# Output projection, second norm and dense layer as one pipeline over groups, and router logits 96 columns wide

**Profiler page.** The page is one execution under the profiler, slowest core; times in us unless marked ns, Lnnn a source line. Parts: engine busy times, 40 slices in busy tenths (PEclk is TensorE's granted clock), DMA queues, the critical chain, the costliest instruction groups (busy, mean ns, idle before and its releaser), DMA issues.

```text
span 996.0 us, 14383 instructions
## 1 busy us (share of the span) xinstructions
PE 656.4 (66%) x4276; PEld 520.2 (52%) x4277; DVE 729.2 (73%) x1705; ACT 519.5 (52%) x1060; POOL 470.0 (47%) x316
## 2 busy tenths in 40 slices
PE   2896314974898767878878787786719992139700
PEld 2776204861343256767767677776515771038700
DVE  5775684537974589999999999998486877844311
ACT  1552001330347889999999999996713331012200
POOL 2000004737400059898988989898071000037474
PEclk9996555996999879999999999999868995559955
DMA  8002001431100213333333333332300002003433
GB/s 198 3 1 65 20 0 26 109 72 53 33 0 6 35 48 102 97 106 97 105 95 104 99 99 104 97 104 77 105 0 1 1 1 85 0 21 98 82 88 85
DMA packets 61912, 62.81 MB, mean 63 GB/s; under 512 B 9092, under 2 KB 42820, under 8 KB 61860
## 3 DMA queue, kind: packets, MB, share of 16 engines
q1 hardware_dynamic: 57316, 52.84, 18.5%
q0 software_dynamic: 4544, 9.32, 4.4%
HBM read 50.46 MB, written 11.67 MB: 62 GB/s over the span
## 4 chain that ended last, share of the span: by engine, by line
DVE 31%; ACT 24%; PE 22%; POOL 8%; issue 8%; DMA 4%; DVEq 1%; ACTq 0%; SPq 0%; POOLq 0%
ACT work L717 12%; DVE work L1145 11%; POOL work L548 5%; ACT wfold L703 5%; DVE work L890 4%; ACT dBuT L703 4%; POOL r_zs L553 3%; PE bank L1557 2%; DMA work<-normed_rows,source 2%; PE decay_ps L1287 2%; PE decay_ps L1440 2%; PE bank L1546 2%; PE bank L1431 1%; DVE work L800 1%; PE decay_ps L1546 1%
## 5 line engine op out<-in xcount | busy, mean ns | idle before, releaser
L1145 DVE TENSOR_TENSOR_SCAN work<-work,decay_ps 128x1024 f32<-128x1024 f32 x128 | 292.1, 2283 | 2.4 <-PE decay_ps L1483 2.4
L564 POOL TENSOR_TENSOR work<-work,C_bc 128x1024 f32<-128x1024 f32 x86 | 205.1, 2385 | 117.4 <-DVE work L1145 117.4
L548 POOL DMA_INDIRECT work<-normed_rows,source x78 | 74.4, 953 | 310.8 <-DVE source L990 286.9
L717 ACT ACTIVATE work<-r_delta,Aneg 128x510 f32<-128x510 f32 x256 | 170.1, 712 | 7.8 <-DVE work L1145 6.3
L1496 PE MATMUL bank<-ident,work 128*128 128x128 f32 x1024 | 133.8, 274 | 2.8 <-POOL work L564 2.7
L1496 PEld LDWEIGHTS bank<-ident,work 128*128 128x128 f32 x1024 | 116.4, 142 | 3.5 <-POOL work L564 3.5
L564 POOL TENSOR_TENSOR work<-work,win_s 128x1024 f32<-128x1024 f32 x42 | 100.3, 2387 | 10.7 <-DVE work L1145 10.7
L1483 PE MATMUL decay_ps<-ident,dBuT 128*128 128x128 f32 x512 | 68.7, 278 | 35.5 <-DVE dBuT L1137 35.1
L1483 PE MATMUL decay_ps<-ident,wfold 128*128 128x128 f32 x512 | 70.2, 281 | 33.1 <-DVE wfold L1137 24.2
L703 ACT ACTIVATE wfold<-duT,B_T 128x256 f32<-128x256 f32 x192 | 82.8, 495 | 0.0
L703 ACT ACTIVATE dBuT<-duT,B_T 128x256 f32<-128x256 f32 x192 | 82.8, 495 | 0.0
(11 more groups left out here) (241 smaller groups left out, 1279.5 us busy)
## 6 DMA issues: line engine op xcount, KB each, us to landing
C_bc<-routed_out SPq DMA_DIRECT2D x86, 256.0 KB, 3.1
win_s<-routed_out SPq DMA_DIRECT2D x42, 256.0 KB, 3.1
routed_out<-work SPq DMA_DIRECT2D x26, 192.0 KB
normed_rows<-r_zs SPq DMA_DIRECT2D x2, 2048.0 KB, 8.8
X<-in_L_attn_a_input_data SPq DMA_DIRECT2D x4, 512.0 KB, 5.9
r_du<-in_L_ffn_W SPq DMA_DIRECT2D x2, 1024.0 KB, 7.0
r_du<-in_L_ffn_W SPq DMA_DIRECT2D x4, 512.0 KB, 8.5
out<-X SPq DMA_DIRECT2D x8, 256.0 KB, 2.3
```

The source lines that it names most:

```text
L548: pool.indirect_dma_start(out=xin[:, i % 2, s, :], out_offset=None, in_=normed_rows, in_offset=bass.IndirectOffsetOnAxis(ap=source[:, k:k ...
L564: pool.tensor_tensor(h[:, m % 4], h[:, m % 4], col(C_bc[m % 3]).broadcast_to([P, NB, G]), ALU.mult).then_inc(c_hC, 1)
L717: last = A(o, d, ACT.Exp, scale=Aneg[:, b, n:n + 1])
L1145: V.tensor_tensor_scan(h[:, m % 4].rearrange("p b t -> p (b t)"), decay[:, m % 2].rearrange("p b t -> p (b t)"), decay_ps[:, m % 2].rearra ...
```

**Starting point.**

- median of 3 runs: 995.11 us (994.89 to 996.78)
- the profiled execution: 998.34 us, span of the trace 996.0 us
- granted TensorE clock, mean: 0.856
- busy: PE / DVE / ACT / POOL: 656.4 / 729.2 / 519.5 / 470.0 us
- largest shares of the chain that ended last: DVE 31%, ACT 24%, PE 22%

**Computes.**

```
x = x + attention(norm(x))
x = x + experts(norm(x))        # router: softmax(norm(x) @ Wg), 8 experts, capacity 512
x = x + layer_b(norm(x))
x = x + experts(norm(x))        # the same weights again

def layer_b(x):                 # x here is n = norm(x) of the layer before
    x = x + mamba(norm(x, g1, b1))                     # ends in y @ w_out
    h = norm(x, g2, b2)
    h = gelu(h @ w_ff1 + b_ff1) @ w_ff2 + b_ff2        # 128 -> 512 -> 128
    return x + h
```

**Modification.** The projection loop, the factor chain over 32 tiles, GpSimd's additions and the dense loop are replaced by one pipeline that is unrolled over groups. On TensorE the projections of groups 0 and 1 stand among the last sums of the recurrence, and later ones two groups ahead of the dense layer. VectorE makes from the projection's PSUM both a (X times rs plus PSUM, into XA) and the new residual (X times rs + 1 plus PSUM, into X) in `mixed`, then takes statistics of a; `finished` adds the second layer's PSUM and the missing shift; one factor chain per period serves both the norm of a for group i and the norm of the tokens for group i - 3 (`factors_of`). ScalarE normalises a (`mixed_rows`) and applies g2 and b2 while copying the transposes. The bias b_ff2 comes in as a matmul of three bf16 parts before the second layer. Projection and token transposes share bank 4. The logits are computed with Wg_s padded by zeros to 96 columns, 8 of which ScalarE copies from one bank into SBUF, per group, in both routers. The dense matrices are loaded during the last group of the recurrence.

```diff
+        logits_s = carve(5248, E, NT)
...
-        yT = wff[:, :, :].rearrange("p a (k d) -> p (a k) d", d=DI)
+        yT = [wff[:, :, :].rearrange("p a (k d) -> p (a k) d", d=DI)] * (NG - 1) + [dBuT1[:, :, :]]
...
+                if g == NG - 1 and n == Y_TURNS[1] + 4:
+                    sp.wait_ge(c_yd, NB * (NG - 1))
+                    sp.dma_start(wff1_s, w_ff1).then_inc(s_ff, 16)
+                    sp.dma_start(wff2_s, w_ff2.rearrange("(c p) d -> p c d", p=P)).then_inc(s_ff, 16)
+            sp.wait_ge(c_uT_ps, NG * GT)
...
-                pool.tensor_tensor(xt, xt, xa, ALU.add).then_inc(d_xa, 1)
...
-                pool.tensor_tensor(xt, xt, col(bff2_s[:, :]).broadcast_to([P, GT, D]), ALU.add).then_inc(d_xa, 1)
+            pool.wait_ge(c_dBu, STEPS)
+            pool.wait_ge(d_x, 1)
...
+            def kept_logits(f, g):
+                act.wait_ge(f.logits, g + 1)
+                A(logits_s[:, :, g * GT:(g + 1) * GT],
+                  bank[7][:, 0:GT * WIDE].rearrange("p (q w) -> p w q", w=WIDE)[:, 0:E, :],
+                  ACT.Copy).then_inc(f.logits_s, 1)
...
                     act.wait_ge(f.turn.ps, g + 1)
                     A(xsT[:, g % 2], bank[g % 4], ACT.Copy).then_inc(f.turn.xT, 1)
+                    if g > 0:
+                        kept_logits(f, g - 1)
+                kept_logits(f, NG - 1)
...
+            act.preload_act_table(ACT.Gelu_apprx_tanh)
+            act.wait_ge(c_dBu, STEPS)
             turned_y(NG - 1)
...
-                        act.wait_ge(c_gated, NB * NG)
...
-                    A(ygs[:, s], xm[:, :, bass.ds(i * (2 * G) + s * G, G)], ACT.Copy).then_inc(p_yg, 1)
...
+            def mixed_rows(g):
+                act.wait_ge(d_factors, g + 1)
...
+                last.then_inc(d_turn.xs, 1)
+            def mixed_turned(g):
+                act.wait_ge(d_turn.ps, g + 1)
+                A(xsT_d, bank[5], ACT.Identity, scale=g2[:, 0:1], bias=b2[:, 0:1]).then_inc(d_turn.xT, 1)
             def hidden(g):
                 for c in range(FFC):
                     act.wait_ge(d_h_ps, g * FFC + (c + 1))
...
+                    A(hT[:, c], bank[HIDDEN_BANK[c]], ACT.Gelu_apprx_tanh, bias=bff1_s[:, c:c + 1]).then_inc(d_h, 1)
...
+            mixed_rows(0)
+            mixed_turned(0)
+            mixed_rows(1)
+            for g in range(NG):
+                hidden(g)
+                if g >= BEHIND:
+                    kept(g - BEHIND)
+                if g + 1 < NG:
+                    mixed_turned(g + 1)
+                if g >= BEHIND - 1:
+                    tokens_turned(g - (BEHIND - 1))
+                if g + 2 < NG:
+                    mixed_rows(g + 2)
...
+            tokens_turned(NG - 1)
+            kept(NG - 1)
...
-                dve.wait_ge(f.logits, NG + f.ahead)
+                logits = logits_s
+                dve.wait_ge(f.logits_s, NG)
...
-            norm_factors()
...
+            def mixed(g):
+                dve.wait_ge(p_out_ps, g + 1)
                 for q in range(GT):
...
+                    j = g * GT + q
+                    ch.step(V.scalar_tensor_tensor(out=XA[:, j, :], in0=X[:, j, :], scalar=rs[:, j:j + 1],
+                                                   in1=bank[OUT_BANK][:, q * P:(q + 1) * P], op0=ALU.mult,
+                                                   op1=ALU.add))
+                for q in range(GT):
+                    j = g * GT + q
+                    last = V.scalar_tensor_tensor(out=X[:, j, :], in0=X[:, j, :], scalar=gate[:, j:j + 1],
+                                                  in1=bank[OUT_BANK][:, q * P:(q + 1) * P], op0=ALU.mult,
+                                                  op1=ALU.add)
+                last.then_inc(p_xa, 1)
+                ch.wait()
+                for q in range(GT):
+                    ch.step(V.bn_stats(stats[:, slot(g, 0) + q, :], XA[:, g * GT + q, :]))
+            def factors_of(i):
+                a = slot(i, 0 if i < NG else 1)
+                b = slot(i, 1 if i >= BEHIND else 0) + GT
+                if 1 < i < NG + 2:
+                    dve.wait_ge(d_turn.xs, i - 1)
+                ch.wait()
+                norm_factors(slice(a, b), b - a, slice(1, 2))
...
+            def finished(g):
                 dve.wait_ge(d_y_ps, g + 1)
...
+                dve.wait_ge(p_xa, g + 1)
                 for q in range(GT):
...
+                    j = g * GT + q
+                    last = V.scalar_tensor_tensor(out=X[:, j, :], in0=X[:, j, :], scalar=nmr[:, j:j + 1],
+                                                  in1=bank[0][:, q * P:(q + 1) * P], op0=ALU.add, op1=ALU.add)
+                last.then_inc(d_x, 1)
+                dve.wait_ge(d_x, g + 1)
                 for q in range(GT):
...
+                    ch.step(V.bn_stats(stats[:, slot(g + BEHIND, 1) + q, :], X[:, g * GT + q, :]))
+            def token_rows(g):
+                for q in range(GT):
+                    at = slot(g + BEHIND, 1) + q
+                    last = V.tensor_scalar(XN[:, g * GT + q, :], X[:, g * GT + q, :], rs2[:, at:at + 1],
+                                           nmr2[:, at:at + 1], ALU.mult, ALU.add)
                 last.then_inc(f.turn.xs, 1)
...
-            dense_out(NG - 1, 0)
+            mixed(0)
+            factors_of(0)
+            mixed(1)
+            gated(NG - 1, 0)
+            factors_of(1)
+            mixed(2)
+            factors_of(2)
+            gated(NG - 1, 1)
+            for g in range(1, NG + 1):
+                finished(g - 1)
+                if g + 2 < NG:
+                    mixed(g + 2)
+                factors_of(g + 2)
+                token_rows(g - 1)
...
-                o = bank[7][:, 0:E * NT].rearrange("p (e j) -> p e j", e=E)[:, :, bass.ds(j, 1)]
...
+            def logits_of(q, xT):
+                return mm(bank[7][:, q * WIDE:(q + 1) * WIDE], xT, Wg_s[:, :], start=True, stop=True)
...
                 def logits(g):
                     pe_.wait_ge(f.turn.xT, g + 1)
+                    if g > 0:
+                        pe_.wait_ge(f.logits_s, g)
                     for q in range(GT):
-                        last = logits_of(g * GT + q, xsT[:, g % 2, q * P:(q + 1) * P])
+                        last = logits_of(q, xsT[:, g % 2, q * P:(q + 1) * P])
                     last.then_inc(f.logits, 1)
...
+            def out_proj(g):
+                pe_.wait_ge(c_gated, NB * (g + 1))
+                if g > 0:
+                    pe_.wait_ge(p_xa, g)
+                else:
+                    pe_.wait_ge(c_h, STEPS - 1)
+                if g > BEHIND + 1:
+                    pe_.wait_ge(ffn[1].turn.xT, g - (BEHIND + 1))
+                for q in range(GT):
+                    j = g * GT + q
+                    for b in range(NB):
+                        last = mm(bank[OUT_BANK][:, q * P:(q + 1) * P], xm[:, b, j * P:(j + 1) * P], wout_s[:, b, :],
+                                  start=(b == 0), stop=(b == NB - 1))
+                last.then_inc(p_out_ps, 1)
...
+                if m == STEPS or m == STEPS + 1:
+                    out_proj(m - STEPS)
+            def mixed_turned(g):
+                pe_.wait_ge(d_turn.xs, g + 1)
+                for q in range(GT):
+                    last = tr(bank[5][:, q * P:(q + 1) * P], xs_d[:, q, :], ident[:, :])
+                last.then_inc(d_turn.ps, 1)
+            def hidden(g):
                 pe_.wait_ge(d_turn.xT, g + 1)
                 for c in range(FFC):
...
+                    mm(bank[HIDDEN_BANK[c]], wff1_s[:, c * P:(c + 1) * P], xsT_d, start=True,
                        stop=True).then_inc(d_h_ps, 1)
...
+            def dense_out(g):
+                pe_.wait_ge(d_x, g)
+                mm(bank[0], ones_b[0:3, :], col(bff2_parts[:, :]).broadcast_to([3, GT, D]), start=True, stop=False,
+                   skip_group_check=True)
                 for q in range(GT):
                     for c in range(FFC):
                         if q == 0:
                             pe_.wait_ge(d_h, g * FFC + (c + 1))
...
+                        last = mm(bank[0][:, q * P:(q + 1) * P], hT[:, c, q * P:(q + 1) * P], wff2_s[:, c, :],
+                                  start=False, stop=(c == FFC - 1), skip_group_check=True)
                 last.then_inc(d_y_ps, 1)
...
+            def tokens_turned(g):
                 pe_.wait_ge(ffn[1].turn.xs, g + 1)
+                pe_.wait_ge(p_xa, min(g + 5, NG))
+                if g > 0:
+                    pe_.wait_ge(ffn[1].turn.xT, g)
                 for q in range(GT):
...
+                    last = tr(bank[OUT_BANK][:, q * P:(q + 1) * P], XN[:, g * GT + q, :], ident[:, :])
                 last.then_inc(ffn[1].turn.ps, 1)
             def logits(g):
                 pe_.wait_ge(ffn[1].turn.xT, g + 1)
+                if g > 0:
+                    pe_.wait_ge(ffn[1].logits_s, g)
                 for q in range(GT):
...
```

(103 more changed lines are left out.)

125 lines of the change are left out of this document (49 added, 76 removed).

**Forecast.** Bounds: VectorE in the unchanged recurrence, TensorE in dense layer and, at half clock, first router, with waits between. Gains 32.6 (last scan to second router) + 6.0 (first router) - 0.5 (loads) = 38.1; 995.11 - 38.1 = 957.0 us, range 950 to 968.

**Outcome.** New time over old: 0.963, so faster.

The changed kernel took 959.08 us in the median of four runs (956.70 to 961.99), the kernel before 995.94 us beside it (994.89 to 997.77): a ratio of 0.963, with a 95% interval of 0.9604 to 0.9656. The profiled execution took 961.45 us around a span of 959.6. Busy times per engine moved little: TensorE 652.0 (656.4 before), VectorE 718.6 (729.2), ScalarE 520.7 (519.5), GpSimd 448.9 (470.0). So it was mostly waiting that went.

The account below looks back on a forecast made before the run.

Parts of the forecast that it names:

- First router: First router's logits, 96 instead of 8 columns wide: TensorE's clock rises 4 to 8 us after 86.01; 6 us gained.
- the clock that stays: Rival, chance 0.16: TensorE's clock does not rise in the first router; 6 us lost, 0 to 4 added, time 965.
- a clock held back by the transposes: First router: transposes do not count as busy, so the clock might stay at 1.2 GHz; time 963 to 967.
- Start: Last scan to group 0's second layer: VectorE's chain through groups 0 and 1 sets it; second layer ends about 716.5.
- Removed chain: Between last projection and dense layer: 14 us chain of factors for 32 tiles, VectorE's steps stretched by GpSimd's additions, goes.
- the bias: Bias matmul per pipeline group, three rows and 512 columns in bf16: 0.22 us, at least nothing, at most 0.45.
- Period: One group in the pipeline: TensorE is the bound with 10.96 us, against VectorE's 10.2 and ScalarE's 6.4.
- VectorE as the bound: Rival, chance 0.13: VectorE's operations set the pipeline's period, 12 us; time 965.
- lockstep: Rival, chance 0.03: TensorE and VectorE wait for each other at a shared bank, 21.2 us per group; time about 1034.
- Tail: Last second layer's end to second router's first reduction: 11.75 us of latency, including 0.3 for the hand-over from TensorE.
- the table load: In the tail: the exponential's table load of 1.28 us, hidden before, now adds 0.35.
- The rest: Dense matrices loaded during the last scan steps may delay a C row: 0.5 us lost, at most 1.

**Why the prediction was right.**

957.0 was forecast and 959.08 measured; from the median before that is 38.1 forecast against 36 to 37. Its own steps:

**First router.** Right in mechanism and size: 6.08 and 5.21 gained, 6.0 forecast, and the run with 8 columns gives it back. The clock rose 4.4 to 5.9 us after the stage began, over the eight profiles with 96 columns (forecast 4 to 8); the logits at the full clock took 1.04 instead of 0.89. Of the two rivals about this stage none came: not the clock that stays, nor a clock held back by the transposes. The rule behind that (the Trainium skill, "TensorE: Matmul & The Clock Gate", Part 4: PE-mode transpose) is not tested by the width runs, since transposes are only 0.44 of 1.48 us per group there; the recurrence, at a granted clock of 1.00 for 100 us, remains what speaks against it.

**Start.** The path was the one named, VectorE's chain through groups 0 and 1. Against the last product the second layer of group 0 ended at +19.1 us instead of the forecast +20.5; mixing with its statistics took 2.94 (3.4 forecast), the gating 0.59. That TensorE might be at half clock here, up to 4 us, did not happen; where the early start is undone it does, for about 8. The 691.2 that the forecast starts from is not the end of the last product but one, as it says (that ended at about 693.6), but of the one before; the first projection stands behind the sum of that one, so the time fits the program all the same.

**Removed chain.** Said in one sentence, that GpSimd's additions stretch VectorE's steps; shown by leaving them out: 7.8 us in the chain and 2.8 in the first rows. The distances make a ladder: 135.4 before, 122.7 without the additions, 117.2 with the pipeline started late, 101.0 after. In the first step 2.2 us are not the additions' but the clock's, since the last sum and the first y ran at 2.4 GHz in that profile (1.11 against the 1.98 of the earlier trace rows, 1.12 against 2.07, 0.45 against 0.87). By these profiles nearly half of the 34.4 is the early start, and about half of that is clock; some 10.6 (7.8 + 2.8) are the additions; and 5.4 are the overlap of projection and dense layer by itself, which also pays for the bias, the residuals and the stretches at half clock of the run with the late start. By the medians the three steps are 9.5, 8 to 9 (14.1 with the first router in it) and 13 to 14. That the projection loop had gone at ScalarE's pace is part of what the overlap hides; no run separates it.

**Period.** 10.96 forecast, 11.05 measured; projection 1.79 (1.78), logits 0.86 (0.89). The failed term here is the bias: 0.22, with a bound of 0.45, against 0.52. Its own row of 0.32 was inside the bounds; the 0.20 that the next instruction pays was forecast nowhere. The first layer made up for part of it, with 3.44 (0.86 + 1.72 + 0.86) instead of the 3.62 that were left over in the earlier trace rows. From the end of the first second layer to that of the last it was 71.1 us (70.5 forecast). VectorE as the bound is excluded by leaving out its statistics, and lockstep by the window with no gap.

**Tail.** 10.80 us to the reduction against 11.4 (11.75 less 0.35 for the table load): the hand-over from TensorE took 0.03 and not 0.3, the last copy 0.20. The table load came in the place named.

**The rest.** The last products stayed 2.57 us apart, so the dense layer's loads cost nothing (0.5 forecast). What was forecast nowhere is what the untouched stages do. In the first profile of the changed kernel they took back 0.88 between first router and softplus, 1.92 in softplus and 1.25 behind the second router, so that of the steps' 6.08 + 34.4 = 40.5 us 36.4 were left. In the second they gave 0.29, 1.33 and 0.18 on top of 5.21 + 34.4, so 41.4. Both differences are taken from one execution before (998.34, above its median), and the second from the fastest of six after; the medians give 36 to 37. The steps were 1.5 to 2.4 us better than forecast and the untouched stages took as much back in the median, so that the total came out so close is partly luck.

**What to carry to other kernels.**

Where a stage of small matmuls shows TensorE fully busy at half clock, wider output columns can be the cheaper way: 96 instead of 8 cost 0.15 us per group at 1.2 GHz (1.75 against 1.60) and took 5 to 6 us off 20, but 32 did nothing, so try it on the chip. Count GpSimd's work beside short VectorE chains as VectorE's time, and start the next stage's TensorE work before the last one drains, for the clock as well as for the wait. When pricing an added instruction, leave room for what the instruction behind it pays.

**What the runs showed of the hardware that was not expected.**

A matmul of three rows and 512 columns in bf16 cost 0.32 us in its own row and 0.15 to 0.20 in the next instructions', wherever it stood. A VectorE operation of 0.2 us took 2.49 beside a GpSimd IOTA that reads no tensor, and ended as that ended. And an unchanged softplus loop of eight groups took 35.5 us in eight profiles of the changed program and its variants and 38.7 in two, with a mean clock of 0.84 to 0.88 and of 0.73 over the loop.
